# Transposed embedding rows: per-group DMA loads replaced by TensorE transposes and ScalarE copies

## What was changed

For all groups but the first, the four DMA loads of `x0r` are taken out of SyncE's program. In their place TensorE transposes the group's base rows (`shifted[0:39, g % 2, 0]`, 39 partitions x 128 columns, four times) into `misc_ps` after unit 5 of the first slot of the group before (for group 1 of the first tile, after unit 5 of slot 2), and ScalarE copies the 128 x 156 result to `x0r` after its unit 6. All readers of `x0r` wait for the count of these copies. `misc_ps` is now shared over the whole run between the transposes and the third layer, with waits on `x0r_copied` and `s3_copied` in both directions; SyncE's refill of `shifted` waits for the transposes, and ScalarE's copy waits until VectorE and GpSimd are done with the same `x0r` buffer.

```diff
--- before.py
+++ after.py
@@ -59,6 +59,8 @@
 HIGH_X1_AT = (2, 9)
 LOW_X1_AT = (3, 0)
 SUM_X1_AT = (3, 2)
+TURN_X0R_AT = {1: (0, 5), 2: (4, 5), 3: (8, 5), 0: (12, 5)}
+COPY_X0R_AT = {1: (0, 6), 2: (4, 6), 3: (8, 6), 0: (12, 6)}
 
 GRAM_AT = {i: ((i + 2) % SLOTS, 3) for i in range(SLOTS)} | {1: (4, 4), 2: (4, 8)}
 COPY_GRAM_AT = {i: ((i + 2) % SLOTS, 6) for i in range(SLOTS)} | {0: (4, 1), 1: (4, 6), 2: (4, 9)}
@@ -72,6 +74,14 @@
 
 PAIRS = (FIELDS + 1) // 2
 EMPTY_PLACE = FIELDS
+
+
+def turn_x0r_at(g, first):
+    return (2, 5) if first and g == 1 else TURN_X0R_AT[g]
+
+
+def copy_x0r_at(g, first):
+    return (2, 6) if first and g == 1 else COPY_X0R_AT[g]
 
 
 def unit_fields(u):
@@ -189,7 +199,6 @@
         shifted_in = [sem("shifted_in0"), sem("shifted_in1")]
         x0r_turned = sem("x0r_turned")
         x0r_copied = sem("x0r_copied")
-        x0r_in = [sem("x0r_in0"), sem("x0r_in1")]
         first_products = sem("first_products")
         products_made = sem("products_made")
         pairs_high = sem("pairs_high")
@@ -233,11 +242,6 @@
         def group_in(t, g):
             return shifted_in[g % 2], (t * (GROUPS // 2) + g // 2 + g % 2) * SHIFT_DMAS * 16
 
-        def x0r_ready(t, g):
-            if isinstance(t, int) and t == 0 and g == 0:
-                return x0r_copied, 1
-            return x0r_in[g % 2], (t * (GROUPS // 2) + g // 2 + g % 2) * SLOTS_G * 16
-
         def rows_gathered(t, g):
             return gathered[g % 2], (t * (GROUPS // 2) + g // 2 + 1) * TAKES * 16
 
@@ -305,45 +309,26 @@
                     return
                 if not (isinstance(n, int) and n < 2):
                     sp.wait_ge(pairs_used, (n - 1) * CHUNKS)
-                    if isinstance(n, int) and n == 2:
-                        sp.wait_ge(x0r_turned, 1)
+                    sp.wait_ge(x0r_turned, n - 1)
                 sp.wait_ge(stored, (n + 1) * STORES * 16)
                 for i in range(PER_CHUNK):
                     base_dma(sp, g, i, shifted_in[g % 2])
                 for a, b in SHIFT_PARTS:
                     chunks_dma(sp, g, a, b, shifted_in[g % 2])
 
-            def x0r_group(t, g):
-
-                n = t * GROUPS + g
-                if not (isinstance(n, int) and n < 2):
-                    sp.wait_ge(gram_made, (n - 1) * SLOTS_G)
-                for j in range(SLOTS_G):
-                    sp.dma_start(x0r[:, g % 2, j, 0:FIELDS],
-                                 rows[g, 0:FIELDS, j * ROWS:(j + 1) * ROWS].rearrange("f r -> r f"),
-                                 allow_slow_non_contiguous=True
-                                 ).then_inc(x0r_in[g % 2], 16)
-
             def body(t, first, left):
                 for g in range(GROUPS):
-                    if not first:
-                        sp.wait_ge(*x0r_ready(t - 1, g))
                     store_group(t, g)
                     shift_group(t, g)
-                    if g:
-                        if not first or g > 1:
-                            x0r_group(t, g - 1)
-                    elif not first:
-                        x0r_group(t - 1, GROUPS - 1)
                     if first and g == 3:
 
                         sp.wait_ge(w1_low, UNITS)
                         sp.dma_start(W2[:], w2).then_inc(w1_in, 16)
 
             tiles(sp, body)
-            x0r_group(TILES - 1, GROUPS - 1)
 
             sp.wait_ge(pairs_used, TILES * GROUPS * CHUNKS)
+            sp.wait_ge(x0r_turned, TILES * GROUPS)
             for dst, src in ((WT1_raw[:], wt1), (WT1d3_raw, wt1d), (dense3_raw[:], dense_t),
                              (BT1[:], bt1), (BT2[:], bt2), (WT3[:], wt3)):
                 sp.dma_start(dst, src).then_inc(tower_in, 16)
@@ -411,7 +396,7 @@
                 g, j = divmod(i, SLOTS_G)
                 if j == 0:
 
-                    pool.wait_ge(*x0r_ready(t, g))
+                    pool.wait_ge(x0r_copied, t * GROUPS + g + 1)
 
                 if not isinstance(slot, int) or slot >= SPREAD_RING:
                     pool.wait_ge(gram_made, slot - SPREAD_RING + 1)
@@ -426,6 +411,7 @@
                     if n == 0:
 
                         pool.wait_ge(pairs_used, TILES * GROUPS * CHUNKS)
+                        pool.wait_ge(x0r_turned, TILES * GROUPS)
                         pool.wait_ge(x1_low, 2 * TILES * GROUPS)
                         pool.wait_ge(s3_copied, TILES)
                     elif n == 3:
@@ -499,10 +485,16 @@
             act.wait_ge(w0_summed, 1)
             nc.scalar.activation(W0h[:], W0[:, 0:CHUNKS:SPLIT_EVERY, :], ACT.Copy).then_inc(w0_high, 1)
 
-            def copy_x0r():
-                act.wait_ge(x0r_turned, 1)
-                act.wait_ge(ones_set, 1)
-                nc.scalar.activation(x0r[:, 0, :, 0:FIELDS],
+            def copy_x0r(t, g):
+                n = t * GROUPS + g
+                act.wait_ge(x0r_turned, n + 1)
+                if isinstance(n, int) and n < 2:
+                    act.wait_ge(ones_set, 1)
+                else:
+
+                    act.wait_ge(vector_scaled, (n - 1) * SLOTS_G * NV)
+                    act.wait_ge(spread_made, (n - 1) * SLOTS_G)
+                nc.scalar.activation(x0r[:, g % 2, :, 0:FIELDS],
                                      misc_ps[:, 0:SLOTS_G * FIELDS].rearrange("p (j f) -> p j f", f=FIELDS),
                                      ACT.Copy).then_inc(x0r_copied, 1)
 
@@ -542,14 +534,14 @@
             act.wait_ge(stored, STORES * 16)
             for i in range(PER_CHUNK):
                 base_dma(act, 0, i, first_base_in)
-            copy_x0r()
+            copy_x0r(0, 0)
             high_x1(0, 0)
 
             def body(t, first, left):
                 for i in range(SLOTS):
                     g, j = divmod(i, SLOTS_G)
                     if j == 0:
-                        act.wait_ge(*x0r_ready(t, g))
+                        act.wait_ge(x0r_copied, t * GROUPS + g + 1)
 
                     if not (first and i < 2):
                         act.wait_ge(x2_summed, (t * SLOTS + i - 1) * 2)
@@ -560,6 +552,12 @@
                                 copy_gram(t, slot)
                             elif place == (i, u) and not first:
                                 copy_gram(t - 1, slot)
+                        for gn in range(GROUPS):
+                            if gn == 0 and not left:
+                                continue
+                            tn = t if gn else t + 1
+                            if copy_x0r_at(gn, first) == (i, u):
+                                copy_x0r(tn, gn)
                         if HIGH_X1_AT == (j, u) and (g + 1 < GROUPS or left):
                             high_x1(t + (g + 1) // GROUPS, (g + 1) % GROUPS)
 
@@ -699,7 +697,7 @@
                 for i in range(SLOTS):
                     g, j = divmod(i, SLOTS_G)
                     if j == 0:
-                        dve.wait_ge(*x0r_ready(t, g))
+                        dve.wait_ge(x0r_copied, t * GROUPS + g + 1)
                     before = not (first and i == 0)
                     tb, ib = (t, i - 1) if i else (t - 1, SLOTS - 1)
                     for step in range(5):
@@ -753,11 +751,20 @@
 
         @block.tensor
         def _(pe):
-            def turn_x0r():
-                pe.wait_ge(first_base_in, PER_CHUNK * 16)
+            def ready_x0r(t, g):
+                n = t * GROUPS + g
+                if isinstance(n, int) and n == 0:
+                    pe.wait_ge(first_base_in, PER_CHUNK * 16)
+                else:
+                    pe.wait_ge(*group_in(t, g))
+                    pe.wait_ge(x0r_copied, n)
+                if g == 2 and not (isinstance(t, int) and t == 0):
+                    pe.wait_ge(s3_copied, 2 * t)
+
+            def turn_x0r(g):
                 for j in range(SLOTS_G):
                     mm = nc.tensor.transpose(misc_ps[:, j * FIELDS:(j + 1) * FIELDS],
-                                             shifted[0:FIELDS, 0, 0, j * ROWS:(j + 1) * ROWS],
+                                             shifted[0:FIELDS, g % 2, 0, j * ROWS:(j + 1) * ROWS],
                                              eye[0:FIELDS, 0:FIELDS])
                 mm.then_inc(x0r_turned, 1)
 
@@ -818,10 +825,12 @@
                 if fields[0] == 0:
                     pe.wait_ge(gram_copied, (t + 1) * SLOTS)
                     pe.wait_ge(w1_in, 32)
-                    if isinstance(t, int) and t == 0:
-                        pe.wait_ge(x0r_copied, 1)
+                    if isinstance(t, int) and t == TILES - 1:
+
+                        pe.wait_ge(x0r_copied, TILES * GROUPS)
+                        pe.wait_ge(s3_copied, 2 * t)
                     else:
-                        pe.wait_ge(s3_copied, 2 * t)
+                        pe.wait_ge(x0r_copied, (t + 1) * GROUPS + 2)
                 for f in fields:
                     mm = nc.tensor.matmul(misc_ps[:, 0:TILE_B], W2[:, f, :], gram[:, f, :],
                                           start=(f == 0), stop=(f == FIELDS - 1))
@@ -838,7 +847,8 @@
 
```

(9 more changed lines are left out.)

## The program it belongs to

```python
e = jnp.stack([tbl_0[ids[:, 0]], ..., tbl_38[ids[:, 38]]], axis=1)      # (1024, 39, 16)
x0 = xk = e
for W in (f0, f1, f2):                       # (39*39,128), (128*39,128), (128*39,128)
    z = jnp.einsum('bfd,bgd->bfgd', x0, xk).reshape(b, f * g, d)
    cur = jnp.einsum('bpd,pm->bmd', z, W)
    outs.append(cur)
    xk = cur
z = jnp.sum(jnp.concatenate(outs, axis=1), axis=-1)
h = jnp.concatenate([z, dense_ctx], axis=1)
h = jnp.maximum(h @ W_top1 + b_top1, 0.0)
h = jnp.maximum(h @ W_top2 + b_top2, 0.0)
y = h @ W_top3
```

## Baseline

| | before |
|---|---|
| time, median of 3 runs (range) | 1304.35 us (1303.7 to 1306.93) |
| profiled execution: its time, its span | 1304.35 us, 1302.5 us |
| PE (TensorE matmul) busy | 1257.0 us, 97% |
| PEld (TensorE weight load) busy | 993.7 us, 76% |
| DVE (VectorE) busy | 1019.5 us, 78% |
| ACT (ScalarE) busy | 1007.0 us, 77% |
| POOL (GpSimd) busy | 921.8 us, 71% |
| mean granted TensorE clock | 0.993 |
| DMA packets, of them under 512 B | 782919, 760698 |
| x0r loads: issues, KB each, issue to landing | 124, 19.5 KB, 12.5 us |
| GpSimd idle before `spread` until an x0r load landed | 124.7 us, 29 times |
| first group: the ScalarE copy of x0r | 0.300 us |

### Profiler output for the unedited kernel

How to read it: one execution, slowest core, us unless ns; L and a number is a source line. 1 busy time by engine, 2 the same in 40 slices (tenths; PEclk the granted TensorE clock), 3 DMA queues, 4 the chain that set the end, 5 groups by cost and what they waited for, 6 DMA issues and landing times. The chain is left out here.

```text
span 1302.5 us, 21096 instructions
## 1 busy us (share of the span) xinstructions
PE 1257.0 (97%) x5624; PEld 993.7 (76%) x5624; DVE 1019.5 (78%) x769; ACT 1007.0 (77%) x3636; POOL 921.8 (71%) x962
## 2 busy tenths in 40 slices
PE   6889999999999999999999999999999999999998
PEld 6566777877787777877778777877778777877777
DVE  2567877788868888788877888788877888688991
ACT  1567877788878888788878888688887888788951
POOL 7687788778887787768887687868877687752200
PEclk9989999999999999999999999999999999999999
DMA  6636665555554555545554555545554545542300
GB/s 181 140 13 90 125 72 72 72 72 38 53 66 63 72 71 71 71 22 59 67 72 71 71 71 47 54 47 71 71 71 71 68 23 62 67 70 3 42 17 1
DMA packets 782919, 83.35 MB, mean 64 GB/s; under 512 B 760698, under 2 KB 767200, under 8 KB 782592
## 3 DMA queue, kind: packets, MB, share of 16 engines
q1 hardware_dynamic: 772452, 79.80, 48.5%
q0 software_dynamic: 10240, 2.58, 1.9%
q10 hardware_dynamic: 156, 0.24, 0.1%
HBM read 74.37 MB, written 8.20 MB: 63 GB/s over the span
## 5 line engine op out<-in xcount | busy, mean ns | idle before, releaser
L524 ACT ACTIVATE scaled<-ring,x0r 128x128 f32<-128x128 f32 x3456 | 961.1, 437 | 221.2 <-PE ring L804 196.2
L676 DVE TENSOR_REDUCE x<-scaled 128x64 f32<-128x2560 f32 x256 | 719.1, 2809 | 0.1
L800 PE MATMUL ring<-W1h,x1h 128*128 128x512 f32 (+1 forms) x1280 | 569.6, 445 | 22.7 <-DVE scaled L659 17.9
L804 PE MATMUL ring<-W1h,x1l 128*128 128x512 f32 (+1 forms) x1280 | 499.2, 390 | 0.0
L801 PE MATMUL ring<-W1l,x1h 128*128 128x512 f32 (+1 forms) x1280 | 498.9, 390 | 0.0
L659 DVE TENSOR_TENSOR scaled<-ring,x0r 128x512 f32<-128x512 f32 x384 | 262.2, 687 | 223.5 <-PE ring L804 211.8
L380 POOL DMA_INDIRECT emb<-in_tables,idx x320 | 310.9, 971 | 79.9 <-issue 74.7
L800 PEld LDWEIGHTS ring<-W1h,x1h 128*128 128x128 f32 x1280 | 241.8, 189 | 101.5 <-DVE scaled L659 30.3
L389 POOL TENSOR_TENSOR shifted<-shifted 117x512 f32<-117x512 f32 (+1 forms) x217 | 281.1, 1296 | 28.2 <-DMA shifted<-rows 26.9
L801 PEld LDWEIGHTS ring<-W1l,x1h 128*128 128x128 f32 x1280 | 242.5, 189 | 64.8 <-issue 20.4
L804 PEld LDWEIGHTS ring<-W1h,x1l 128*128 128x128 f32 x1280 | 241.2, 188 | 53.4 <-DVE x1l L639 0.4
(11 more groups left out here) (75 smaller groups left out, 428.9 us busy)
## 6 DMA issues: line engine op xcount, KB each, us to landing
shifted<-rows SPq DMA_DIRECT2D x64, 468.0 KB
shifted<-rows SPq DMA_DIRECT2D x32, 702.0 KB
shifted<-rows SPq DMA_DIRECT2D x93, 78.0 KB
rows<-emb SPq DMA_DIRECT2D x96, 72.0 KB
emb<-in_tables,idx POOLq DMA_INDIRECT x320
W<-in_w SPq DMA_DIRECT2D x2, 2496.0 KB, 13.1
x0r<-rows SPq DMA_DIRECT2D x124, 19.5 KB, 12.5
WT_raw<-in_wt SPq DMA_DIRECT2D x1, 768.0 KB, 10.6
```

The lines of the kernel that those rows point to most:

```text
L524: last = nc.scalar.activation(scaled[:, i % 2, pair, :, j2], ring[u % RING][:, (f - a) * CROSS:(f - a + 1) * CROSS], ACT.Copy, scale=x0r[: ...
L676: nc.vector.tensor_reduce(x2[:, i % X2_RING, cols], scaled[:, i % 2, :, cols, :].rearrange("p q m j -> p m q j"), AX.XY, ALU.add).then_inc ...
L800: nc.tensor.matmul(dst, x1h[:, g % 2, c], W1h[:, w], start=True, stop=False)
L804: nc.tensor.matmul(dst, x1l[:, g % 2, c], W1h[:, w], start=False, stop=True).then_inc(unit_made, 1)
```

## Timing with the edit

Run time went up by 0.77%.

| | before | after |
|---|---|---|
| time, median of 4 runs (range) | 1304.98 us (1303.7 to 1306.93) | 1315.04 us (1313.37 to 1316.16) |
| ratio, 95% interval | | 1.0077 [1.0061, 1.0091] |
| span of the profiled execution | 1302.5 us | 1311.2 us |
| PE busy, instructions | 1257.0 us, 5624 | 1269.5 us, 5748 |
| DMA packets | 782919 | 161932 |

The account below looks back on a forecast made before the run. TensorE was taken as the bound. From 1304.35 us, 10.5 us were added for the transposes and 8 us subtracted for the removed x0r waits and lighter DMA traffic, giving 1307 us, range 1299 to 1314 us.

Parts of the forecast that it names:

- What bounds the kernel: Middle of the run: TensorE, busy 148.30 of 150.00 us, is the bound; slow x0r loads matter only where TensorE ran dry.
- The gain in the fill: Early in the run: removing x0r waits gives back 7.1 us, plus perhaps 1 us from lighter DMA traffic.
- The extra microsecond for lighter traffic: First fill: lighter DMA traffic may give 1 us more, beyond the 7.1 us.
- The price of a group: TensorE between units: four transposes cost 0.28 to 0.44 us a group; 31 x 0.34 = 10.5 us, all on the path.
- hid behind running matmuls: Strongest opposing case: transposes hide on TensorE, 0.15 us a group (4.7 us), fill gives 10 us, 1299 us; chance of faster 0.22.
- The price of one transpose: TensorE, first group: about 0.07 us from start to start; third-layer matmuls, 0.11 us a record, set the upper end.
- the upper bound: Two third-layer matmuls between units, four records of 128 columns, stretched a unit from 0.70 to 1.14 us, 0.11 us a record.
- The copies on ScalarE cost nothing: ScalarE: 31 copies, 0.30 us each, fit into its 27 idle us per 150.
- The tail: End of the run: left as it is, with no term in the sum.

## Review

### Why the prediction was wrong

The main cause of the outcome: each group of four 39-row transposes takes 0.56 us of a full TensorE, 31 x 0.56 = 17.4 us in all, and 0.30 us of each is not work but bubbles at the two ends: with at most 64 rows the weight loads are not pulled ahead across the border to and from the kernel's other matmuls (78 rows and more). With the same transposes made 65 rows tall instead of 64 a group cost 0.295 instead of 0.59 us, and the kernel took 1306.7 instead of 1315.0 us. Against the price stands a gain of 6.6 us, once, in the first tile, where TensorE no longer runs dry behind slow loads of x0r. The sum is 10.8 us; measured were 10.1, from 1304.98 to 1315.04 us.

- **What bounds the kernel: right.** The prediction said that TensorE, busy for 148.30 of 150 us, sets the pace, so that the slow loads of x0r matter only where TensorE ran dry behind them. The share of the DMA engines fell from 0.54 to 0.26 in the middle of the run, GpSimd's 124.7 us of waits for x0r vanished (its wait is now for the gram matmuls, 152.3 us), and neither moved the tile period down: without the loads a tile took 152.74 us, of which 4 x 0.56 are its groups of transposes, and the 150.50 us that are left are the period before the change. With the transposes in the first tile alone and the DMA loads kept from then on, a tile took 150.52 us.
- **The gain in the fill: right in its mechanism, put 1.4 us too high.** It was put at 7.1 us, the idle time and the clock's dip in two stretches of the first tile, and 1 us for lighter traffic. The two stretches gave 4.5 and 1.8 us, together 6.3, in the changed kernel and in all four others with transposes: of their 3.36 and 1.89 us of idle time 0.64 us each stayed, where TensorE waits for VectorE and not for x0r. By the marker of the first tile the gain is 6.6 us, and 6.5 us with the transposes in the first tile alone, a kernel that took 1299.85 us against 1303.11 for the one before. What is above 6.3 lies in when the first unit started, 0.3 us earlier, and that start differs by up to 4 us from one profiled kernel to another. The extra microsecond for lighter traffic did not show: in the largest stall, at 60 to 80 us, the DMA share fell from 0.57 to 0.12 and TensorE was idle for 4.8 us before and after, waiting for GpSimd's `spread`.
- **The price of a group: the step that failed.** It was put at 0.34 us, between 0.28 us, four times the 0.07 us from start to start seen in the very first group, and 0.44 us, four times the 0.11 us that a third-layer record adds to a unit. It measured 0.56 us, above both, and nothing of it hid behind running matmuls, which the prediction had allowed for at 0.15 us a group. The price of one transpose was right at its lower end: issuing each transpose twice raised the tile by 1.03 us, which is 0.064 us a transpose. But a pitch inside a group leaves out its ends. The third-layer matmuls that served as the upper bound have 128 rows, like their neighbours; their weight loads slide under the matmul before (0.22 us ahead of their own), and four records, 0.11 us apart, add 0.44 us and nothing more. The 39-row transposes pay 0.10 us before the first and about 0.2 us behind the last. The row of the first group could not show it, as TensorE had just been waiting for a DMA and went on to wait for VectorE. The term was 10.5 us and measured 17.4. These 6.9 us are most of the 8.2 us between the forecast sum of 1306.85 and the measured 1315.04; the gain, 6.6 us instead of 8, is the rest. The upper end of the stated range, 1314 us, left no room for a price that no row had measured in place.
- **The copies on ScalarE cost nothing: right.** They took 0.328 us each, where ScalarE had 26 us of idle time in 150 (the prediction said 27), and it still waits for TensorE, 213.2 us in all. The transposes, bubbles included, account for the whole 2.24 us a tile.
- **The tail: left out of the sum, and not touched by the change.** From VectorE's last copy of the third layer to the end of the span it was 29.8 us before and 28.2 after, by the clock and not by the change. In the kernel before TensorE was granted 0.92 of full speed there, in the changed kernel 0.99; before, it fell to its lower level (1.2 GHz) behind the first sixteen one-column matmuls, to which TensorE had come after 0.78 us of idle time: from 1280 to 1284 us it was 0.59 on average, and the matmuls of 512 columns stood 0.43 us apart instead of 0.23. The other profiled kernels had 28.2 us at 0.98 or 0.99 and 29.7 us at 0.93 or 0.94, with and without transposes. What decides whether the clock falls there stays open.

That the bubbles end between 64 and 65 rows is shown, with the moving columns growing from 64 to 65 alongside. Few moving columns alone leave no bubble: behind sixteen matmuls of 128 rows and one moving column the next started on their own pitch of 0.11 us. That was seen behind such a block and not ahead of one. What the array does at the border is not seen in the traces. The Trainium skill, TensorEngine Tiling (Array Packing), says in Key Properties that a change of tiling mode drains TensorE, and its Performance Considerations tie 2x row tiling to contract dimensions up to 64. If transposes of 39 and 64 rows run in such a mode and those of 65 rows do not, which no trace shows directly, the drain would stop the pull-ahead at both ends of the first two and not of the third. The traces agree with that: 0.36 us of idle before the weight load with 39 and 64 rows, none with 65. The same skill, TensorE: Matmul & The Clock Gate, step 1 of Part 2, says that weight loads are pulled ahead of running matmuls; here that holds between matmuls on the same side of the border (0.23 us ahead for the ring's matmuls) and not across it.

### What to carry to other kernels

Before moving work onto the engine that is already full, price it in place, with the neighbours it will have: the pitch inside a group plus what the two changes of shape cost, counted once per group. The slow transfers that nobody on the critical path waited for cost nothing here (150.5 us a tile with them, and without them outside the transposes), so take the new path only where a wait was real: here in the first tile, where the transposes alone made the kernel 0.28% faster, while over all tiles the same transposes made it 0.77% slower. If small-row matmuls have to stand between large ones, try more rows (65 instead of 39 saved 0.26 us a group) and put them in one block (four more in the same block added 0.257 us and no new bubbles).

### What the runs showed of the hardware

- Between matmuls of 128 rows, four transposes cost 0.59 us with 64 rows and 0.295 us with 65; their own weight loads take about the same, 138 and 141 ns in the median.
- A transpose of 39 rows by 128 columns costs 0.064 us in a row of them. With 65 rows and 65 moving columns four cost 0.295 us in all, at most 0.074 us each, so 26 more columns are hardly felt.
- Sixteen matmuls of 128 rows and one moving column, each with its own weight load, started 0.11 us apart, and the 80-row matmul behind them started 0.11 us after the last.
- Loads of single four-byte elements, 620,987 packets and 26 of the 48.5% of the DMA engines' time, did not lengthen a tile: it took 150.5 us with them and, outside its four groups of transposes, 152.74 - 4 x 0.56 = 150.5 us without. GpSimd did wait for them, 124.7 us in all, with no effect on the time after the fill.
